# Adaptive-layer-norm block on one core: both normalisations on POOL, bias matmuls over 128 rows, programs without loops

## The chip, the cores and the metric

The kernel runs on one core of a Trainium2 chip. The metric is the device time of one execution in microseconds; the time of a kernel is the median over its runs.

## The reference

The block takes x of 8 batches x 1024 rows x 256 features in fp32 and a conditioning vector c of 8 x 256.

```python
mod = (silu(c) @ wmod)                       # 6 vectors of 256 per batch: sa, ca, ga, sb, cb, gb
ga, gb = sign-kept, magnitude at least 0.25
h = layernorm(x) * (1 + ca) + sa
q, k, v = h @ Wq + bq, h @ Wk + bk, h @ Wv + bv      # 16 heads of 16
q, k = elu(q) + 1, elu(k) + 1                         # linear attention
kv = sum over rows of k^T v ;  out = (q @ kv) / (q . sum(k) + 1e-6)
x = x + ga * (out @ Wo + bo)
h = layernorm(x) * (1 + cb) + sb
hid = h @ W1 + b1                                     # 1024 hidden features
act = relu(hid + coef * sin(theta + 0.1 * hid))       # coef per hidden feature
x = x + gb * (act @ W2 + b2)
```

Both layer norms are over the 256 features: each row is (x - mean) * (var + 1e-5)^(-1/2).

## The kernel before, in words

**Tiling.** A batch of 1024 rows is held as 128 partitions x 8 row tiles of 256 features. Four row tiles are a group of 512 rows; there are 16 groups, two per batch. Weights and moving operands of the large products are split into a high and a low part (fp32r), and every product is made of three matmuls (`passes`, L1021 to L1023: high x high, high x low, low x high), with 512 or 256 columns each.

**Stages of a group.** Group H is normalised (a): DVE takes statistics (`stats_a`), POOL makes rstd from the variance (`rstd_a`, with a power, L374), DVE applies mean and rstd (`apply_a`, L767, four row tiles of 256 into xn_a), TensorE transposes (`transpose_a`), ACT and DVE evacuate as high and low parts times 1 + ca (`hT_high`, `hT_low`). `project` (L1039) makes q, k and v of a row tile: six matmuls of 512 columns into a bank of Q, a bias matmul (L1051: weights ones of 2 x 128, moving operand two rows of 512, the high and low part of the bias), six of 256 columns into V. ACT and DVE form elu + 1 (`negative_part`, `exps`, `positive_part`), POOL adds (`add_exp_k`, `add_exp_q`), `sum_kv` accumulates k^T v over a batch. Then per batch: `read_kv` on DVE, `turn_kv` and `m_products` on TensorE. For group J: q is scaled by its normaliser (`q_times_ksum`, `normaliser`, `q_scale`), transposed (`transpose_q`, L1098), `attention_out` multiplies with the merged matrix (a bias matmul of two rows first, L1109), DVE adds x (`add_x`). Normalisation b follows in the same way: `stats_b` on DVE, `rstd_b` on POOL (power, L381), `apply_b` on DVE (L846, xn_b), `transpose_h` (L1122), `h2_high`, `h2_low`. For group G the ffn runs in eight steps f of 128 hidden features: `ffn_up`, ACT's `turns` (the sine's argument as an integer number of turns), DVE's `fraction`, ACT's `sine`, DVE's `add_sine` (L867), POOL's `add_bias` (L414), ACT's `act_high`, DVE's `act_low` (L873), `ffn_down` (three steps behind; at f = 0 two bias matmuls of two rows, L1149). `gate_out` and `residual` (L422) end the group.

**Order.** There is no planner: each engine's program is written out by hand, with semaphores between them, and every engine works strictly in the order of its program. A function `window(b, g, ...)` on each engine holds the eight ffn steps of group G = 2b + g, and places between them the steps of group J = G + 1 (attention's output, normalisation b) and of group H = G + 4 (normalisation a, projections). Before the windows, a start part brings four groups to that point. `windows` (L208) writes out the two windows of batch 0, then a hardware loop (`Fori`) of batches 1 to 5, then the windows of batches 6 and 7. In the loop, waits are against registers (`stand_wait`, L220). The last four windows have no group H; there J's steps stand one ffn step later (`late`).

In a window with both J and H the order around the change is:

- DVE: f = 0 stats_a; f = 1 add_sine, fraction, act_low, **apply_a**; f = 2 add_x, add_sine, fraction, act_low, gate_out, add_x, cur_b copy (L832) and first half of stats_b; f = 3 second half of stats_b; f = 4 hT_low, **apply_b**, add_sine, fraction, act_low, (read_kv where g = 0), h2_low.
- POOL: f = 0 rstd_a; f = 1 add_exp_k, add_bias; f = 3 residual, rstd_b, add_bias; f = 4 add_exp_q; f = 5 q_times_ksum; f = 7 q_scale.
- TensorE: f = 0 transpose_q; f = 1 and 2 attention_out; f = 3 ffn_down with the b2 bias pair, transpose_a; f = 4 transpose_h; f = 5 turn_kv (g = 0), projection 0; f = 6 projections 1 and 2; f = 7 projection 3.

SP issues all loads and stores of x, and per batch the small rows of biases (two rows of 512: `load_qk_rows`, `load_o_rows`) and gates. The per-batch constants lie in `cst`; DVE copies the part for the current batch into cur_a (L750), cur_b (L832) and cur_f (L890), so that looped code has a fixed address.

Of the kernel before, what the change touches and what calls it, by code (L numbers as in the profile page):

```python
# [6 lines left out]
F32 = mybir.dt.float32  # L7
F32R = mybir.dt.float32r
# [5 lines left out]
P = 128  # L14
# [4 lines left out]
TPG = 4  # L19
# [18 lines left out]
def adaln_block(nc, x, Wq, bq, Wk, bk, Wv, bv, Wo, bo, W1, b1, theta, w_re, w_im, W2, b2, c, wmod, out):  # L38
# [24 lines left out]
    with ctx:  # L63
# [17 lines left out]
        ones2 = sb("ones2", [2, P], F32R)  # L81
        b2_rows = sb("b2_rows", [2, 2 * D], F32R)
# [4 lines left out]
        cur_f = sb("cur_f", [P, 2, CF])  # L87
        cur_a = sb("cur_a", [P, 2, DC])
        cur_b = sb("cur_b", [P, 2, DC])
# [66 lines left out]
        b2h = qk_rows[:, 1, :]  # L156
# [9 lines left out]
        def sem(name):  # L166
# [9 lines left out]
        bias_mm, b1_mm, rows_s, b2hi_s, b2_s = (sem(n) for n in ("bias_mm", "b1_mm", "rows_s", "b2hi_s", "b2_s"))  # L176
        fixed_s, wqkv_hi_s, wqkv_lo_s, w1_hi_s, w1_lo_s, w2_hi_s, w2_lo_s = (
# [6 lines left out]
        cura_s, stat_a, aggr_a, ve_a_s, rs_a_s, xn_a_s = (  # L184
            sem(n) for n in ("cura_s", "stat_a", "aggr_a", "ve_a_s", "rs_a_s", "xn_a_s"))
# [9 lines left out]
        curb_s, stat_b, aggr_b, ve_b_s, rs_b_s, xn_b_s = (  # L195
            sem(n) for n in ("curb_s", "stat_b", "aggr_b", "ve_b_s", "rs_b_s", "xn_b_s"))
        tr_h, h2_hi_s, h2_lo_s = sem("tr_h"), sem("h2_hi_s"), sem("h2_lo_s")

        curf_s, f1_mm, y_s, fr_s, sn_s, t_s, tb_s, ahi_s, alo_s, f2_mm = (
            sem(n) for n in ("curf_s", "f1_mm", "y_s", "fr_s", "sn_s", "t_s", "tb_s", "ahi_s", "alo_s", "f2_mm"))  # L200
# [19 lines left out]
        def stand_wait(eng, held, s, value):  # L220


            if not isinstance(value, int):
                eng.reg_mov(held, value)
                eng.wait_ge(consts, CONSTS)
                eng.wait_ge(s, held)
            else:
                eng.wait_ge(s, value)

        def is_first(b, g):  # L230
            return isinstance(b, int) and b == 0 and g == 0
# [15 lines left out]
        def do_next(b, g):  # L247

            return not isinstance(b, int) or b * GPB + g + 2 < GROUPS

        def is_last(b):
            return isinstance(b, int) and b == BATCH - 1
# [3 lines left out]
        def _(sp):  # L256
# [12 lines left out]
            def load_qk_rows(b):  # L269

                sp.dma_start(qk_rows[:, b % 2, :].bitcast(F32), split_rows[b, :, 0:QK]).then_inc(qk_rows_in, 16)

            def load_o_rows(b):
                sp.dma_start(o_rows[:, :].bitcast(F32), split_rows[b, :, QK:QK + 2 * D]).then_inc(o_rows_in, 16)
# [18 lines left out]
            sp.wait_ge(b2_s, 2)  # L293
            sp.wait_ge(rows_out, 80)
# [51 lines left out]
        def _(gp):  # L346
            held = gp.alloc_register("held")
# [19 lines left out]
            assert made[0] == CONSTS  # L367

            def rstd_a(H):

                stand_wait(gp, held, aggr_a, TPG * H + TPG)
# [19 lines left out]
            def add_exp_q(H, b, g):  # L391

                for pair in range(2):
                    t = slice(2 * pair, 2 * pair + 2)
                    place = q_ring[:, b % 2, g * TPG + 2 * pair:g * TPG + 2 * pair + 2, :]
                    stand_wait(gp, held, qpos_s, TPG * H + 2 * pair + 2)
# [928 lines left out]
```

## Time and profile before

| | us |
|---|---|
| median of 3 runs | 809.47 (809.08 to 813.97) |
| profiled execution, its own time | 812.51 |
| span of the profiled execution | 810.8 |
| TensorE (PE) busy | 745.8 (92%) |
| its weight loads (PEld) busy | 611.9 |
| DVE busy | 608.1 (75%) |
| ACT busy | 431.8 |
| POOL busy | 351.0 |
| mean granted TensorE clock | 0.987 of 2.4 GHz |

The rows come from one profiled execution. Times in them are us from the span's start. A matmul's duration includes its passage through the array, so that neighbours overlap: the pace of TensorE is read from the distance of two starts, not from durations. A row with x8 merges eight instructions. A bracket at a row's end gives the engine's idle time before it and the work that released it.

### The profile page before, as it was taken

What the parts mean: (1) busy time and instruction counts of PE and PEld (TensorE: products, weight loads), DVE (VectorE), ACT (ScalarE), POOL (GpSimd) and SP (SyncE); (2) the same over time, 40 slices, a digit from 0 to 9 for tenths busy, and PEclk for the clock granted to TensorE, in tenths of its full rate; (3) what the DMA queues carried; (4) which work ended last, traced back from release to release, by engine and by line L of the source; (5) the groups of instructions that cost most, each with busy time, mean ns of one, the idle gap of its engine ahead of it and who ended that gap; (6) DMA issues with size and microseconds to landing.
All of it is one profiled execution on the core that took longest, in us unless ns stands there. A gap on an engine that the chain in (4) does not pass through costs nothing.

```text
span 810.8 us, 13122 instructions
## 1 busy us (share of the span) xinstructions
PE 745.8 (92%) x4267; PEld 611.9 (75%) x4267; DVE 608.1 (75%) x1232; ACT 431.8 (53%) x682; POOL 351.0 (43%) x451
## 2 busy tenths in 40 slices
PE   6998879999999998999989999999989999898995
PEld 4676657888777786878878787787868777887785
DVE  4855778696868769686886968687796866877774
ACT  1524365655646574565646556465645656546463
POOL 2033435363534534344554535355343445445332
PEclk9979999999999999999999999999999999999999
DMA  5350000000200002000020002000000000000000
GB/s 184 109 176 2 12 2 1 14 28 0 83 3 15 27 0 84 13 26 0 6 78 13 26 0 84 0 13 26 0 33 13 26 1 33 1 27 2 33 27 26
DMA packets 9907, 25.25 MB, mean 31 GB/s; under 512 B 1026, under 2 KB 6222, under 8 KB 8852
## 3 DMA queue, kind: packets, MB, share of 16 engines
q1 hardware_dynamic: 9740, 24.81, 8.5%
q8 instruction: 17, 0.28, 0.1%
q14 instruction: 14, 0.11, 0.0%
q10 hardware_dynamic: 136, 0.05, 0.0%
HBM read 16.38 MB, written 8.48 MB: 31 GB/s over the span
## 4 chain that ended last, share of the span: by engine, by line
PE 51%; DVE 27%; issue 10%; ACT 5%; POOL 4%; DMA 1%; DVEq 1%; POOLq 0%; SPq 0%; ACTq 0%
PE U L1021 4%; PE U L1023 4%; PE U L1022 4%; DVE xn_a L767 4%; PE Q L1021 4%; PE Y L1021 3%; PE Y L1023 3%; PE Y L1022 3%; PE Q L1023 3%; PE Q L1022 3%; PE V L1021 3%; DVE xn_b L846 3%; DVE a_lo L873 3%; PE Q L1051 3%; DVE wk L860 2%
## 5 line engine op out<-in xcount | busy, mean ns | idle before, releaser
L1021 PE MATMUL Y<-w_hi,a_hi 128*128 128x256 f32 x512 | 150.8, 295 | 2.4 <-DVE a_lo L873 2.4
L860 DVE SCALAR_TENSOR_TENSOR wk<-U,nt 128x512 f32<-128x512 f32 x128 | 87.7, 685 | 79.3 <-ACT nt L548 79.0
L414 POOL TENSOR_SCALAR wk<-wk,cur_f 128x512 f32<-128x512 f32 x128 | 89.8, 702 | 129.8 <-DVE wk L867 129.7
L1023 PE MATMUL Y<-w_hi,a_lo 128*128 128x256 f32 x512 | 144.6, 282 | 0.0
L1022 PE MATMUL Y<-w_lo,a_hi 128*128 128x256 f32 x512 | 144.5, 282 | 0.0
L548 ACT ACTIVATE nt<-U,cur_f 128x512 int32<-128x512 f32 x128 | 87.8, 686 | 98.9 <-PE U L1023 97.2
L873 DVE SCALAR_TENSOR_TENSOR a_lo<-wk,a_hi 128x512 fp32r<-128x512 f32 x128 | 108.9, 851 | 28.3 <-ACT a_hi L562 28.3
L1021 PE MATMUL U<-h_hi,w_hi 128*128 128x512 f32 x256 | 108.8, 425 | 3.0 <-DVE h_lo L852 1.9
L554 ACT ACTIVATE wk<-wk,cur_f 128x512 f32<-128x512 f32 x128 | 92.3, 721 | 31.7 <-DVE wk L860 31.6
L867 DVE SCALAR_TENSOR_TENSOR wk<-wk,gcoef,U 128x512 f32<-128x512 f32 x128 | 93.9, 733 | 18.4 <-ACT wk L554 18.1
L1021 PEld LDWEIGHTS Y<-w_hi,a_hi 128*128 128x128 f32 x512 | 96.6, 189 | 12.6 <-issue 5.8
L502 ACT ACTIVATE er<-Q 128x512 f32<-128x512 f32 x64 | 38.1, 598 | 126.6 <-PE Q L1051 104.1
L1022 PE MATMUL U<-h_lo,w_hi 128*128 128x512 f32 x256 | 101.1, 395 | 0.0
L1023 PE MATMUL U<-h_hi,w_lo 128*128 128x512 f32 x256 | 101.0, 395 | 0.0
L1022 PEld LDWEIGHTS Y<-w_lo,a_hi 128*128 128x128 f32 x512 | 96.4, 188 | 3.2
L1023 PEld LDWEIGHTS Y<-w_hi,a_lo 128*128 128x128 f32 x512 | 96.5, 189 | 0.0
L562 ACT ACTIVATE a_hi<-wk 128x512 fp32r<-128x512 f32 x128 | 79.7, 623 | 24.6 <-POOL wk L414 24.6
L389 POOL TENSOR_TENSOR kf<-kf,er 128x512 f32<-128x512 f32 x32 | 44.5, 1395 | 72.8 <-ACT er L508 72.3
L242 POOL TENSOR_TENSOR qp<-q_ring,rno 128x256 f32<-128x256 f32 x60 | 36.5, 640 | 87.9 <-DVE rno L820 87.9
L422 POOL TENSOR_TENSOR xr<-zv,xr 128x256 f32 (+1 forms) x64 | 45.8, 742 | 34.8 <-DVE zv L884 34.8
L236 POOL TENSOR_TENSOR qp<-q_ring,kvT_ks 128x256 f32<-128x256 f32 x60 | 48.7, 842 | 23.3 <-ACT kvT_ks L527 14.5
L1023 PEld LDWEIGHTS U<-h_hi,w_lo 128*128 128x128 f32 x256 | 48.3, 189 | 11.1
(184 smaller groups left out, 1549.5 us busy)
## 6 DMA issues: line engine op xcount, KB each, us to landing
xr<-in_L_attn_x SPq DMA_DIRECT2D x8, 1024.0 KB, 4.8
out<-xr SPq DMA_DIRECT2D x16, 512.0 KB, 2.6
stage<-in_L_ffn_W SPq DMA_DIRECT2D x2, 1024.0 KB, 5.3
q_ring<-in_L_wmod SPq DMA_DIRECT2D x1, 1536.0 KB, 6.2
ga_b<-full_rows SPq DMA_DIRECT2D x8, 128.0 KB, 2.7
bv_b<-full_rows SPq DMA_DIRECT2D x8, 128.0 KB, 3.0
gb_b<-full_rows SPq DMA_DIRECT2D x8, 128.0 KB, 2.9
stage<-in_L_attn_Wq SPq DMA_DIRECT2D x1, 256.0 KB, 9.0
```

The source lines that it names most:

```text
L236: eng.tensor_tensor(qp[:, t, :], q_ring[:, b % 2, g * TPG + t, :], kvT_ks[:, D:2 * D], ALU.mult).then_inc(q_mul, 1)
L414: gp.tensor_scalar(wk[:, f % 4, :], wk[:, f % 4, :], 1.0, cur_f[:, g, FC + f:FC + f + 1], ALU.mult, ALU.add).then_inc(tb_s, 1)
L422: gp.tensor_tensor(place, zv[:, t, :], place, ALU.add).then_inc(y_out, 1)
L548: act.activation(turns_i[:, f % 2, :], U[f % 2][:, :], ACT.Identity, scale=0.1 / TURN, bias=cur_f[:, g, f:f + 1]).then_inc(y_s, 1)
L554: act.activation(wk[:, f % 4, :], wk[:, f % 4, :], ACT.Sin, scale=SIN_SCALE, bias=cur_f[:, g, 2 * FC + f:2 * FC + f + 1]).then_inc(sn_s, 1)
L562: act.activation(a_hi[:, f % 2, :], wk[:, f % 4, :], ACT.Relu).then_inc(ahi_s, 1)
L860: dve.scalar_tensor_tensor(out=wk[:, f % 4, :], in0=U[f % 2][:, :], scalar=0.1 / TURN, in1=turns_i[:, f % 2, :], op0=ALU.mult, op1=ALU.sub ...
L867: dve.scalar_tensor_tensor(out=wk[:, f % 4, :], in0=wk[:, f % 4, :], scalar=gcoef[:, f:f + 1], in1=U[f % 2][:, :], op0=ALU.mult, op1=ALU.a ...
L873: dve.scalar_tensor_tensor(out=a_lo[:, f % 2, :], in0=wk[:, f % 4, :], scalar=0.0, in1=a_hi[:, f % 2, :].bitcast(F32), op0=ALU.max, op1=AL ...
L1021: pe.matmul(out, a[0], b[0], start=first, stop=False)
L1022: pe.matmul(out, a[0], b[1], start=False, stop=False)
L1023: return pe.matmul(out, a[1], b[0], start=False, stop=last)
```

## The change

1. `apply_a` and `apply_b` of the windows move from DVE to POOL: `apply_a` behind `add_bias` of f = 1, `apply_b` right behind `rstd_b`. The start part keeps them on DVE.
2. The bias matmuls of `project` (batches 1 to 7), `attention_out` and `ffn_down` run over 128 rows: ones of 128 x 128, and row tensors of 128 partitions of which 126 are zero. POOL clears these once at the start.
3. No hardware loop: all 16 windows are written out on every engine, SP too; waits are against constants. The copies cur_a, cur_b and cur_f go, and `cst` is read in place.
4. Waits on TensorE for free PSUM banks are kept in a table (`take`, `freed`): each use waits for the last reader of that bank. `project` of row tile 0 so waits for h2_lo of one bank, where it waited for both. Some waits against overwriting are added, for work of a group or more earlier.

```diff
-        ones2 = sb("ones2", [2, P], F32R)
-        b2_rows = sb("b2_rows", [2, 2 * D], F32R)
+        ones_r = sb("ones_r", [P, P], F32R)
+        b2_rows = sb("b2_rows", [P, 2 * D], F32R)
...
-        qk_rows = sb("qk_rows", [2, 2, QK], F32R)
-        o_rows = sb("o_rows", [2, 2 * D], F32R)
+        qk_rows = sb("qk_rows", [P, 2, QK], F32R)
+        o_rows = sb("o_rows", [P, 2 * D], F32R)
...
-        def windows(eng, window):
-
-            for g in range(GPB):
-                window(0, g, True, True, True)
-            with eng.Fori(1, BATCH - LEAD) as b:
-                for g in range(GPB):
-                    window(b, g, True, True, True)
-            for b in range(BATCH - LEAD, BATCH):
+        def windows(window):
+
+            for b in range(BATCH):
                 for g in range(GPB):
                     G = b * GPB + g
-                    window(b, g, False, G + 1 < GROUPS, G <= LAST_KV)
+                    window(b, g, G + AHEAD < GROUPS, G + 1 < GROUPS, G <= LAST_KV)
...
+            gp.memset(qk_rows[:, :, :].bitcast(F32), 0.0).then_inc(zero_s, 1)
+            gp.memset(b2_rows[:, :].bitcast(F32), 0.0).then_inc(zero_s, 1)
+            gp.memset(o_rows[:, :].bitcast(F32), 0.0).then_inc(zero_s, 1)
...
             def rstd_b(J):
 
-                stand_wait(gp, held, aggr_b, TPG * J + TPG)
+                gp.wait_ge(aggr_b, TPG * J + TPG)
+                if J:
+                    gp.wait_ge(xn_b_s, TPG * J)
                 gp.tensor_scalar(ve_b[:, :], mv_b[:, :, 1], 1.0, LN_EPS, ALU.mult, ALU.add).then_inc(ve_b_s, 1)
                 gp.wait_ge(ve_b_s, J + 1)
                 gp.tensor_tensor(rs_b[:, :], ve_b[:, :], expo[:, :], ALU.pow).then_inc(rs_b_s, 1)
+
+            def apply_a(H, b, g):
+
+                gp.wait_ge(rs_a_s, H + 1)
+                gp.wait_ge(tr_a, 2 * H)
+                for t in range(TPG):
+                    gp.tensor_scalar(xn_a[:, t, :], xr[:, b % XR, g * TPG + t, :], mv_a[:, t, 0:1],
+                                     rs_a[:, t:t + 1], ALU.subtract, ALU.mult).then_inc(xn_a_s, 1)
+
+            def apply_b(J, b, g):
+
+                gp.wait_ge(rs_b_s, J + 1)
+                gp.wait_ge(tr_h, 2 * J)
+                for t in range(TPG):
+                    gp.tensor_scalar(xn_b[:, t, :], xr[:, b % XR, g * TPG + t, :], mv_b[:, t, 0:1],
+                                     rs_b[:, t:t + 1], ALU.subtract, ALU.mult).then_inc(xn_b_s, 1)
...
                     if f == 3 + late and do_b:
                         rstd_b(J)
+                    if f == 3 + late and do_b:
+                        apply_b(J, bj, gj)
                     if f == 1 and do_kv:
                         add_exp_k(H - 1)
                     if f > 0:
-                        add_bias(c - 1, g, f - 1)
+                        add_bias(c - 1, f - 1)
                     elif not first:
-                        add_bias(c - 1, 1 - g, FC - 1)
+                        add_bias(c - 1, FC - 1)
                     if f == 7 and do_b and do_next(b, g):
                         q_scale(J + 1, b + 1, g)
                     if f == 0 and do_a:
                         rstd_a(H)
+                    if f == 1 and do_a:
+                        apply_a(H, b + LEAD, g)
...
@@ vector
-                    if f == 4 + late and do_b:
-                        apply_b(J, bj, gj)
...
-                        scale_a(bh, g)
                         stats_a(H, bh, g)
...
-                    if f == 1 and do_a:
-                        apply_a(H, bh, g)
...
-                    if f == 5 and not (is_last(b) and g == 1):
-                        take_constants(bj, gj)
...
@@ tensor
+            freed = {}
+
+            def take(bank):
+
+                if bank in freed:
+                    pe.wait_ge(*freed[bank])
...
             def project(H, t, b, h=hT):
 
                 sl = slice(t * P, (t + 1) * P)
+                if t == 0:
+                    pe.wait_ge(hT_lo_s, 2 * H + 2)
+                take(t % 2)
+                freed[t % 2] = (kpos_s, TPG * H + t + 1)
...
-                    last = pe.matmul(Q[t % 2][:, :], ones2[:, :], qk_rows[:, b % 2, :], start=False, stop=True)
+                    pe.wait_ge(qk_rows_in, 16 * b)
+                    last = pe.matmul(Q[t % 2][:, :], ones_r[:, :], qk_rows[:, b % 2, :], start=False, stop=True)
                 last.then_inc(qk_mm, 1)
+                if t % 2 == 0:
+                    take("V")
+                    freed["V"] = (v_s, 2 * H + t // 2 + 1)
...
-                pe.matmul(o[:, :], ones2[:, :], o_rows[:, :], start=True, stop=False)
+                if banks is not Y:
+                    bank = (0, "V")[pair]
+                    take(bank)
+                    freed[bank] = (x1_s, 2 * J + pair + 1)
+                pe.matmul(o[:, :], ones_r[:, :], o_rows[:, :], start=True, stop=False)
...
                     if f == 5 and do_a:
-                        pe.wait_ge(qk_rows_in, 16 * (b + LEAD))
-                        pe.wait_ge(h2_lo_s, 2 * J + 2)
-                        pe.wait_ge(x1_s, 2 * J + 2)
                         project(H, 0, bh)
```

## Rows read from the trace of the kernel before

**Rows 1.** Sum of TensorE's waits: who for whom: us in total, times, longest.

```profile
PE Q L1122 <- DVE xn_b L846: 20.4, 15, 2.3
PE KV L1076 <- DVE kvm L800: 6.5, 6, 1.1
PE Q L1021 <- issue: 2.9, 6, 0.5
```

**Rows 2.** Timeline of TensorE, transposes of xn_b: start us, us, what.

```profile
127.15 1.06 PE L1122 MATMUL Q<-ident,xn_b 128*128 128x128 f32 x8 [0.46 <-DVE xn_b L846]
175.56 1.06 PE L1122 MATMUL Q<-ident,xn_b 128*128 128x128 f32 x8 [0.86 <-DVE xn_b L846]
...
221.03 1.06 PE L1122 MATMUL Q<-ident,xn_b 128*128 128x128 f32 x8 [1.30 <-DVE xn_b L846]
270.01 1.06 PE L1122 MATMUL Q<-ident,xn_b 128*128 128x128 f32 x8 [1.27 <-DVE xn_b L846]
...
364.44 1.06 PE L1122 MATMUL Q<-ident,xn_b 128*128 128x128 f32 x8 [1.28 <-DVE xn_b L846]
```

**Rows 3.** Timeline of DVE, steps f = 1 to 4 of one window.

```profile
349.56 2.70 DVE L767 TENSOR_SCALAR xn_a<-xr,mv_a,rs_a 128x256 f32 x4
...
352.78 0.73 DVE L867 SCALAR_TENSOR_TENSOR wk<-wk,gcoef,U 128x512 f32<-128x512 f32 x1
...
356.63 0.54 DVE L832 COPY cur_b<-cst 128x2 f32 x1
...
362.52 1.76 DVE L846 TENSOR_SCALAR xn_b<-xr,mv_b,rs_b 128x256 f32 x4 [0.20 <-POOL rs_b L381]
```

**Rows 4.** Timeline of TensorE around a projection's bias matmul (one of 56).

```profile
369.09 0.40 PE L1022 MATMUL Q<-wqkv_lo,hT_hi 128*128 128x512 f32 x1
369.33 0.40 PE L1023 MATMUL Q<-wqkv_hi,hT_lo 128*128 128x512 f32 x1
369.66 0.49 PE L1051 MATMUL Q<-qk_rows,ones 2*128 x1
370.08 0.39 PE L1021 MATMUL V<-wqkv_hi,hT_hi 128*128 128x256 f32 x1
370.30 0.28 PE L1022 MATMUL V<-wqkv_lo,hT_hi 128*128 128x256 f32 x1
370.42 0.28 PE L1023 MATMUL V<-wqkv_hi,hT_lo 128*128 128x256 f32 x1
```

**Rows 5.** Timeline of TensorE around the attention's and the b2 biases.

```profile
345.89 0.18 PEld L1109 LDWEIGHTS Q<-o_rows,ones 2*128 2x128 f32 x1
345.89 0.50 PE L1109 MATMUL Q<-o_rows,ones 2*128 2x512 f32 x1
346.32 1.99 PE L1113 MATMUL Q<-mg,qT 128*128 128x256 f32 x8
...
356.26 0.69 PE L1149 MATMUL Y<-b_rows,ones 2*128 2x512 f32 x2 [0.47 <-DVE zv L884]
356.88 0.39 PE L1021 MATMUL Y<-w_hi,a_hi 128*128 128x256 f32 x1
```

**Rows 6.** Timeline of ACT: the sine of step 1.

```profile
350.59 0.72 ACT L554 ACTIVATE wk<-wk,cur_f 128x512 f32<-128x512 f32 x1
```

**Rows 7.** POOL: timeline behind the power; then the page's groups (busy, mean ns).

```profile
362.49 0.69 POOL L414 TENSOR_SCALAR wk<-wk,cur_f 128x512 f32<-128x512 f32 x1
...
L414 POOL TENSOR_SCALAR wk<-wk,cur_f 128x512 f32<-128x512 f32 x128 | 89.8, 702 | 129.8 <-DVE wk L867 129.7
...
L422 POOL TENSOR_TENSOR xr<-zv,xr 128x256 f32 (+1 forms) x64 | 45.8, 742 | 34.8 <-DVE zv L884 34.8
```

**Rows 8.** Timeline of POOL and TensorE at a window's end.

```profile
384.87 2.37 POOL L242 TENSOR_TENSOR qp<-q_ring,rno 128x256 f32<-128x256 f32 x4 [6.80 <-DVE rno L820]
387.55 1.04 PE L1098 MATMUL Q<-ident,qp 128*128 128x128 f32 x8
```

**Rows 9.** Timeline of POOL at the start: first rstd.

```profile
12.54 0.20 POOL L372 TENSOR_SCALAR ve_a<-mv_a 128x4 f32<-128x4 f32 x1 [9.49 <-DVE mv_a L759]
```

More of the change, by code:

```diff
@@ L247, in do_next @@
         def do_next(b, g):
-            return not isinstance(b, int) or b * GPB + g + 2 < GROUPS
+            return b * GPB + g + 2 < GROUPS
         def is_last(b):
-            return isinstance(b, int) and b == BATCH - 1
+            return b == BATCH - 1
         @block.sync
@@ L464, in window @@
                         add_exp_q(H - 1, b + LEAD - 1 if g == 0 else b + LEAD, 1 - g)
-            windows(gp, window)
-            add_bias(GROUPS * FC - 1, 1, FC - 1)
+            windows(window)
+            add_bias(GROUPS * FC - 1, FC - 1)
             residual(GROUPS - 1, BATCH - 1, 1)
@@ L510, in copy_v @@
             def copy_v(H, pair):
-                first = isinstance(H, int) and H == 0
+                first = H == 0
                 act.wait_ge(v_mm, 2 * H + pair + 1)
@@ L632, in window @@
                         h2_high(J, 1, 1 - g)
-                    sine(c, g, f)
+                    sine(c, f)
                     if f == 5 and g == 0 and not is_last(b):
                         copy_prep(b + 1, J)
-            windows(act, window)
+            windows(window)
             act_high(GROUPS * FC - 2, FC - 2, False)
@@ L643, in _ @@
         def _(dve):
-            held = dve.alloc_register("held")
             chain = [0]
@@ L763, in apply_a @@
                 dve.wait_ge(rs_a_s, H + 1)
-                if not (isinstance(H, int) and H == 0):
+                if H:
                     dve.wait_ge(tr_a, 2 * H)
@@ L804, in gate_m @@
                 dve.wait_ge(m_mm, b + 1)
-                if not (isinstance(b, int) and b == 0):
+                if b:
                     dve.wait_ge(o_mm, 2 * GPB * b)
@@ L842, in apply_b @@
                 dve.wait_ge(rs_b_s, J + 1)
-                if not (isinstance(J, int) and J == 0):
+                if J:
                     dve.wait_ge(tr_h, 2 * J)
@@ L880, in gate_out @@
                 dve.wait_ge(gb_in, 16 * b + 16)
-                if not (isinstance(G, int) and G == 0):
+                if G:
                     dve.wait_ge(y_out, TPG * G)
@@ L1058, in project, with sum_kv @@
                     last.then_inc(v_mm, 1)
-            def sum_kv(H, pair, start, stop):
+            def sum_kv(H, pair):
                 pe.wait_ge(k_s, 2 * H + pair + 1)
                 pe.wait_ge(v_s, 2 * H + pair + 1)
+                start, stop = H % GPB == 0 and pair == 0, H % GPB == GPB - 1 and pair == 1
+                if start and H:
+                    pe.wait_ge(mg_s, H // GPB)
                 for t in (2 * pair, 2 * pair + 1):
@@ L1130, in ffn_up @@
                     pe.wait_ge(h2_lo_s, 2 * G + 2)
-                if not (isinstance(c, int) and c < 2):
+                if c >= 2:
                     pe.wait_ge(t_s, c - 1)
@@ L1145, in ffn_down @@
                 if f == 0:
-                    if not (isinstance(G, int) and G == 0):
+                    if G:
                         pe.wait_ge(z_s, 2 * G)
                     for p in range(2):
-                        pe.matmul(Y[p][:, :], ones2[:, :], b2_rows[:, :], start=True, stop=False)
+                        pe.matmul(Y[p][:, :], ones_r[:, :], b2_rows[:, :], start=True, stop=False)
                 for t in range(TPG):
```

196 lines of the change are left out of this document (90 added, 106 removed).

## The prediction

> **What bounds the kernel now.** I read the busy times first, then the sum of waits, then one window in order of time. TensorE is busy for 745.8 of 810.8 us, and its waits are few and named: 15 of at most 2.3 us for the second normalisation, 6 for the masked KV, 6 unnamed ones after it [rows 1]. So the kernel is TensorE's stream with one tie per window, the transposes of xn_b. Here the reader is to see that TensorE stood for 1.28 us and started 0.16 us after DVE's last xn_b ended (362.52 + 1.76 = 364.28 against 364.44) [rows 2, 3]. From that tie to the next one TensorE runs almost without a gap; ahead of it DVE's chain (ffn steps f = 0 to 3) decides. A change therefore counts in two ways: by TensorE's pace behind the tie, by DVE's and POOL's chain ahead of it.
>
> **Bias matmuls.** In a projection the starts lie 0.24 us apart for 512 columns (369.09 to 369.33) and 0.12 for 256 (370.30 to 370.42). Around the two-row bias matmul they are 0.33, 0.42 and 0.22: from 369.33 to 370.30 there are 0.97 us, where two of 0.235 and one of 0.12 would be 0.59 [rows 4]. Excess 0.38 us. Its weight load starts together with it (both 345.89), not behind the matmul before it: the array is emptied on the way in, and again on the way out [rows 5]. Over 128 rows the bias has the shape of its neighbours, and I take the whole excess as gone. For the attention's bias the exit costs 0.43 - 0.235 = 0.20, with the same 0.09 on the way in: 0.29, twice a window. The b2 pair takes 0.62 instead of 0.47 (356.26 to 356.88), and with 0.10 behind it I take 0.25 [rows 5].
> No row shows a 128-row bias matmul. Bounds: gain nothing (the drain has another cause), or all 0.38; I take 0.38, since every neighbour of 128 rows keeps the 0.24.
> The Trainium skill, "TensorE: Matmul & The Clock Gate", section "Why this matters for your kernels", says that a single matmul over 32 rows takes the same time as one over 128, so by it nothing would be won; "TensorEngine Tiling (Array Packing)", section "Tiling Modes", says that changing the tiling mode drains the engine, and the 0.33 and 0.42 agree with that one. By the first the sum would be 23 us smaller; this is a rival below.
>
> **Normalisation a leaves DVE.** DVE spends 2.70 us on it at f = 1 (349.56) and only then adds x, and adds the sine at 352.78. Without it the sine would be ready first at 350.59 + 0.72 = 351.31 on ACT, behind ACT's own table loads [rows 3, 6]. So 352.78 - 351.35 = 1.43 us are won, not 2.70. Then DVE no longer copies cur_b, 0.54 us long in the same chain, some 0.46 of it a step [rows 3]. Everything up to the statistics of b comes 1.89 us earlier. What might hold it: ffn step 3 and the last down-product of the group before come 0.58 us earlier through the two attention biases; the outputs are gated by DVE in its own order. I find no wait in this stretch that would take it back.
> POOL now does the four xn_a behind its add at f = 1. Its next bias add is delayed by some 0.1 us at most against today, for its sine comes earlier too, and ACT asks for it only behind the turns of step 3, one product of TensorE later: it costs nothing. If that cover were gone, it would be 1.6 us a window.
>
> **Normalisation b moves to POOL.** POOL ends the power at 362.49 [rows 7]. Before, DVE took over and TensorE started at 364.44, 1.95 us later. POOL's price for 128x256 with two operands per partition has no row. Nearest is its tensor_scalar over 512 elements, mean 0.70 us: half is 0.35. The upper bound is its two-input operation over 256, 0.74 us [rows 7]. It is the same kind as the first, so I take 0.40 each (half, and a little for each start). Then, with 0.08 allowed for POOL's wait on itself and 0.16 to TensorE as today, 0.08 + 4 x 0.40 + 0.16 = 1.84: 0.11 us less than now.
> So the tie comes 1.89 + 0.11 = 2.0 us earlier. TensorE itself, released from 0.47 us for zv, 0.58 and 0.25 for biases, would be there at 364.44 - 1.28 - 1.30 = 361.86; it still waits 0.6 us, and POOL sets the time.
> Behind the four, in POOL's order, stands the bias add of step 2, which now starts 1.6 us later relative to the power. ACT's a_hi, DVE's a_lo and TensorE's down-product hang on it: 362.28 (the last xn_b) + 0.69 + 0.1 + 0.62 + 0.1 + 0.68 gives 364.5, and TensorE asks for it some 2.3 us behind the tie at 362.44 (eight transposes and six matmuls of 512 columns), that is 364.7. Just hidden. In the 6 windows with a KV product, DVE reads KV behind a_lo and TensorE already waits for it 1.1 us: there a_lo is 0.3 us later relative to the tie, -1.8 us in all. The 6 unnamed waits, 2.9 us, are for both halves of h2_lo; the new waits ask for the first half alone: +2.9 [rows 1].
>
> **The rest.** At the window's end POOL scales q until 384.87 + 2.37 = 387.24 and TensorE transposes it at 387.55 [rows 8]. With one projection bias faster, TensorE comes at 387.17 and waits until 387.40: 0.23 lost in the 6 windows without KV work, -1.4. Loops: two ties lie 48.41 us apart in the unrolled first batch and 48.98 in the loop [rows 2]; the next interval is 45.47 and includes an entry to the loop. No jump costs that I can tell from the waits, so I take 0; below 0 it reaches 5 x 0.57 = 2.9 us of gain. Three clears on POOL over 2048 elements are at most 2.8 us at the add's rate, ahead of a wait of 9.49 us for the first statistics [rows 9]; without that cover they would delay the start by as much. The copies of constants elsewhere stand where DVE waits for ACT: nothing. Row loads still move two rows each.
>
> **Sum**, against the profiled run's own 812.5 us:
> - the tie, 12 windows with a group ahead: 12 x 2.0 = 24.0
> - projection biases behind it: 48 x 0.38 = 18.2
> - KV windows: 2.9 - 1.8 = 1.1; q's scaling -1.4
> - 3 late windows without group a: 0.58 + 0.25 as TensorE leads there, no DVE gain: 2.6
> - start: 8 two-row biases, 3.0 at most, partly behind POOL: 2.0; a copy in the chain 0.2; last b2 pair 0.3
> Together 47.0, which gives 765.5. The profiled run stands 3.0 us above the median of the runs, so the median becomes **762.5**, in round numbers 763.
>
> **Rivals.**
> A, the forecast: 763. Chance 0.65.
> B, POOL is slow at it, 0.74 us each. Against: its one-input rate. For: DVE and POOL work at once here, and DVE's own xn_a took 0.68 a piece in the mean of this window [rows 3]. The tie comes 4 x 0.34 = 1.36 us later, 15 times: +20, 783. Chance 0.13.
> C, the height of the bias does not matter: the 18.2, 2.0, 0.3 and 2.6 fall away, the tie's 24.0 stays, for POOL sets it. 763 + 23 = 786. Chance 0.12.
> D, slower than before: POOL, in order, becomes the bound at the tie. Every 0.1 us above 0.40 for one xn_b costs 0.4 us a window. The whole gain, 47 / 15 = 3.1 us a window, is eaten from 0.40 + 0.78 = 1.18 us each. At 1.5 us it would be 15 x 4.4 = 66 - 47 = 19 above now, 828. For it speaks only that POOL and DVE slow one another; against it that POOL's 128 adds, most beside a busy DVE, mean 0.70. Chance 0.04.
> E, the change does less than it says: TensorE's stream absorbs the tie's gain, since another link (ACT's table loads at f = 1, the h2 halves) comes late by as much. With half of 24.0 and all of 18.2 it is 775, in the range. Chance 0.06.
>
> **How the numbers follow.** Low end: 763 less 2.9 for the loops, 1.0 for the rest of the start, 3.0 if POOL needs 0.35, and 5 for a tie that TensorE reaches and sets itself: 751. High end: C's 786 with a little for a slower start: 787. A, E and nearly all of B and C lie in it. About 1% is what a measurement can tell from no change. Faster by over 1%: A, B, C, E, less a little for what I overlooked, 0.92; same 0.03; slower 0.05, D and as yet unseen.
>
> **What would show it.** The bias rows of TensorE near 395 ns and starts 0.24 apart right and left of them (else C). POOL's xn_b at 0.40 us each (else B or D). The tie's wait on TensorE near 0.6 us, released by POOL. DVE's sine add at f = 1 right behind ACT's sine. Intervals of some 45.5 and 42 us between ties. Wrong it would be by a wait of TensorE on a_lo at step 2 (POOL's add late) or on POOL's qp of over 0.3 us.

## The result, and the profile after

The changed kernel takes 862.07 us (median of 4 runs, 859.55 to 864.79) against 810.13 us; ratio 1.063, 95% interval 1.058 to 1.068. It is slower, where 763 us were forecast. The profiled execution took 859.55 us, with a span of 857.8. The ratio of each experiment below is to the kernel before in the runs taken beside it (their medians lie at 812 to 814 us), executions in a slower state of the chip left out.

The page: busy times, and the granted clock in 40 slices of the span.

```profile
PE 742.0 (87%) x4267; PEld 646.0 (75%) x4267; DVE 572.1 (67%) x1076; ACT 432.8 (50%) x682; POOL 487.6 (57%) x562
...
PEclk9989798989899898999989999998989999998899
```

DVE lost 36 us of work, as intended, but POOL gained 137. TensorE has the same 4267 matmuls, and idles 116 us instead of 65. The sum of waits names the place (who for whom: us in total, times, longest):

```profile
ACT a_hi L580 <- POOL wk L421: 135.2, 30, 8.3
DVE a_lo L895 <- ACT a_hi L580: 123.7, 42, 6.5
...
PE Q L1155 <- POOL xn_b L387: 79.2, 15, 5.6
```

The tie of [rows 1, 2] is still the tie, but its 15 waits grew from 20.4 to 79.2 us. One window on POOL, in order of time (start us, us):

```profile
367.76 5.37 POOL L379 TENSOR_SCALAR xn_a<-xr,mv_a,rs_a 128x256 f32<-128x256 f32 x4
373.13 0.69 POOL L421 TENSOR_SCALAR wk<-wk,cst 128x512 f32<-128x512 f32 x1
...
379.60 4.84 POOL L387 TENSOR_SCALAR xn_b<-xr,mv_b,rs_b 128x256 f32<-128x256 f32 x4
384.43 1.37 POOL L421 TENSOR_SCALAR wk<-wk,cst 128x512 f32<-128x512 f32 x2
385.77 2.52 POOL L404 TENSOR_TENSOR q_ring<-q_ring,er 128x512 f32<-128x512 f32 x2
```

Four tiles of xn_b take 4.84 us, 1.2 us each, where 0.40 each was put into the sum, and DVE had needed 1.76 for all four [rows 3]. The last row, the addition of elu(q)'s two parts, has two tensors as inputs; it matters further down.

TensorE's timeline, one window from the transposes of q to the next:

```profile
358.43 1.03 PE L1124 MATMUL Q<-ident,qp 128*128 128x128 f32 x8
...
371.14 0.62 PE L1182 MATMUL Y<-b_rows,ones_r 128*128 128x512 f32 x2
...
384.50 1.97 PE L1155 MATMUL Q<-ident,xn_b 128*128 128x128 f32 x8 [5.61 <-POOL xn_b L387]
...
387.12 0.63 PE L1030 MATMUL U<-h_hi,w_lo 128*128 128x512 f32 x1
...
408.62 1.10 PE L1124 MATMUL Q<-ident,qp 128*128 128x128 f32 x8
```

These three marks cut every window into segments that all kernels share: from the transposes of q to the b2 bias (the front), from there to the transposes of xn_b (the tie's segment), and from the tie to the next transposes of q (behind the tie). Here they are 12.71, 13.36 and 24.12 us. Before the change the answering window had 14.16 (342.10 to 356.26), 8.18 (to 364.44) and 23.11 (to 387.55) [rows 2, 5, 8]; it begins with this row of the kernel before:

```profile
342.10 1.03 PE L1098 MATMUL Q<-ident,qp 128*128 128x128 f32 x8
```

So the front did win 1.4 us; the tie's segment lost 5.2, and behind the tie there is 1.0 of loss where 1.5 of gain was forecast. This window is one of the 4 (of 12) with the longest tie's segment; in 7 others it is 12.3 us, a loss of 4.1.

Behind the tie the clock fell. The busy times of two stretches of 7 us (engines in the order PE, PEld, DVE, ACT, POOL; then the granted clock):

```profile
384.00:391.00 7.00, 6.50 (x27) 5.48 (x28) 5.18 (x5) 3.71 (x6) 4.38 (x6) 0.60 0.01 2
391.00:398.00 7.00, 7.00 (x42) 6.18 (x41) 4.61 (x9) 4.00 (x7) 4.54 (x6) 1.00 0.00 0
```

After 5.6 us without a matmul TensorE runs at 1.2 GHz (matmuls of 512 columns in 0.63 us, their starts 0.43 apart, where at 2.4 GHz it is 0.24) before it is back at 2.4. Before the change the granted clock is 1.00 in every stretch from 118 to 668 us of the span. Whether this costs anything is asked below.

The bias matmuls, over 128 rows, did what was forecast:

```profile
340.92 0.40 PE L1030 MATMUL Q<-wqkv_hi,hT_lo 128*128 128x512 f32 x1
341.16 0.40 PE L1068 MATMUL Q<-qk_rows,ones_r 128*128 128x512 f32 x1
341.39 0.28 PE L1028 MATMUL V<-wqkv_hi,hT_hi 128*128 128x256 f32 x1
341.51 0.28 PE L1029 MATMUL V<-wqkv_lo,hT_hi 128*128 128x256 f32 x1
```

Starts are 0.24, 0.23 and 0.12 us apart, 0.59 in all, where there were 0.97 [rows 4].

### The profile page after: what moved, and what is told of

Read it like the earlier page. It is cut to its first block and busy times, and to the rows that moved or that the text cites. A ratio compares the mean times of both kernels' runs of the same rounds, so it can differ in the third digit from the quotient of the medians.

```text
span 857.8 us, 11842 instructions
## 1 busy us (share of the span) xinstructions
PE 742.0 (87%) x4267; PEld 646.0 (75%) x4267; DVE 572.1 (67%) x1076; ACT 432.8 (50%) x682; POOL 487.6 (57%) x562
## 5 line engine op out<-in xcount | busy, mean ns | idle before, releaser
L895 DVE SCALAR_TENSOR_TENSOR a_lo<-wk,a_hi 128x512 fp32r<-128x512 f32 x128 | 147.2, 1150 | 123.7 <-ACT a_hi L580 123.7
L421 POOL TENSOR_SCALAR wk<-wk,cst 128x512 f32<-128x512 f32 x128 | 89.7, 704 | 98.4 <-DVE wk L889 98.4
L566 ACT ACTIVATE nt<-U,cst 128x512 int32<-128x512 f32 x128 | 87.9, 687 | 113.2 <-PE U L1030 111.5
L1028 PE MATMUL U<-h_hi,w_hi 128*128 128x512 f32 x256 | 116.7, 456 | 4.2 <-DVE wk L889 2.3
L1029 PE MATMUL U<-h_lo,w_hi 128*128 128x512 f32 x256 | 108.0, 422 | 0.0
L1030 PE MATMUL U<-h_hi,w_lo 128*128 128x512 f32 x256 | 107.8, 421 | 0.0
L572 ACT ACTIVATE wk<-wk,cst 128x512 f32<-128x512 f32 x128 | 92.1, 719 | 16.6 <-DVE wk L882 16.3
L1155 PE MATMUL Q<-ident,xn_b 128*128 128x128 f32 x120 | 28.7, 418 | 79.2 <-POOL xn_b L387 79.2
L1155 PEld LDWEIGHTS Q<-ident,xn_b 128*128 128x128 f32 x120 | 22.8, 218 | 82.2 <-POOL xn_b L387 82.2
L387 POOL TENSOR_SCALAR xn_b<-xr,mv_b,rs_b 128x256 f32<-128x256 f32 x60 | 72.6, 1224 | 1.6
```

Of the source, the lines that this page charges most:

```text
L387: gp.tensor_scalar(xn_b[:, t, :], xr[:, b % XR, g * TPG + t, :], mv_b[:, t, 0:1], rs_b[:, t:t + 1], ALU.subtract, ALU.mult).then_inc(xn_b_ ...
L421: gp.tensor_scalar(wk[:, f % 4, :], wk[:, f % 4, :], 1.0, cst[:, c // FC // GPB, FC + f:FC + f + 1], ALU.mult, ALU.add).then_inc(tb_s, 1)
L566: act.activation(turns_i[:, f % 2, :], U[f % 2][:, :], ACT.Identity, scale=0.1 / TURN, bias=cst[:, c // FC // GPB, f:f + 1]).then_inc(y_s, 1)
L572: act.activation(wk[:, f % 4, :], wk[:, f % 4, :], ACT.Sin, scale=SIN_SCALE, bias=cst[:, c // FC // GPB, 2 * FC + f:2 * FC + f + 1]).then_ ...
L895: dve.scalar_tensor_tensor(out=a_lo[:, f % 2, :], in0=wk[:, f % 4, :], scalar=0.0, in1=a_hi[:, f % 2, :].bitcast(F32), op0=ALU.max, op1=AL ...
L1028: pe.matmul(out, a[0], b[0], start=first, stop=False)
```

## The experiments

**1 and 2. Which part of the change costs?** The first kernel puts both normalisations back on DVE, the second also cuts the bias matmuls to two rows.

```diff
@@ e1_dve: POOL
-                    if f == 3 + late and do_b:
-                        apply_b(J, bj, gj)
-                    if f == 1 and do_a:
-                        apply_a(H, b + LEAD, g)
@@ DVE, in their old places
+                    if f == 1 and do_a:
+                        apply_a(H, bh, g)
+                    if f == 4 + late and do_b:
+                        apply_b(J, bj, gj)
@@ e2_loops_out: in addition, in all three places
-                    last = pe.matmul(Q[t % 2][:, :], ones_r[:, :], qk_rows[:, b % 2, :], start=False, stop=True)
+                    last = pe.matmul(Q[t % 2][:, :], ones_r[0:2, :], qk_rows[0:2, b % 2, :], start=False, stop=True)
```

> The changed kernel with both normalisations put back on DVE; 128-row biases and programs without loops stay. Theory (POOL takes 1.22 us for each 128x256 tile, and this alone, with the TensorE clock that falls in the wait it makes, turns the gain into a loss): the biases and the shorter DVE chain show alone, 48 x 0.38 = 18 us, 2 to 3 us for the start, about 15 x 0.5 for the copy of cur_b and 1 to 4 for waits and loops, 775 to 785 us, granted clock back near 0.987. Rival (written-out programs or the new waits cost time too): above 800 us.

> The same with the bias matmuls over two rows again (weights and moving operand cut to the first two partitions): left of the change are the programs without loops, the constants read in place and the new waits. Theory: 797 to 804 us, and its distance to the run with 128-row biases is the worth of the biases, some 20 to 23 us. Rival (the height of a matmul does not matter): no distance between the two. Second rival (written-out programs cost): above 812 us.

Measured: 779.63 us, ratio to before 0.961 (0.955 to 0.966), and 803.83 us, ratio 0.991 (0.987 to 0.994). The move to POOL alone is thus worth 82 us of loss. The bias matmuls are worth 24 us, and what is left, programs without loops, constants in place and the new waits, is worth 1% of gain taken together; whether one of the three costs something that the others win back was not tested. Both times lie in the expected ranges. One window of the first kernel:

```profile
418.84 1.04 PE L1124 MATMUL Q<-ident,qp 128*128 128x128 f32 x8
432.93 0.71 PE L1182 MATMUL Y<-b_rows,ones_r 128*128 128x512 f32 x2 [0.95 <-DVE zv L902]
440.43 1.09 PE L1155 MATMUL Q<-ident,xn_b 128*128 128x128 f32 x8 [0.75 <-DVE xn_b L864]
...
462.05 1.09 PE L1124 MATMUL Q<-ident,qp 128*128 128x128 f32 x8
```

Its segments are 14.09, 7.50 and 21.62 us: the tie's segment is 0.68 shorter than before the change, and the last one 1.49, which is four projection biases at 0.37 us each.

**3 and 12. What does POOL's operation cost, and why?** Groups of POOL operations stand behind the changed kernel's last one, with DVE at rest.

```diff
             residual(GROUPS - 1, BATCH - 1, 1)
+            for t in range(4):
+                gp.tensor_scalar(er[:, t, 0:256], stage[:, 0:256], mv_a[:, t, 0:1], rs_a[:, t:t + 1], ALU.subtract, ALU.mult)
+            for t in range(4):
+                gp.tensor_scalar(er[:, t, 256:512], stage[:, 0:256], 1.0, mv_a[:, t, 0:1], ALU.mult, ALU.add)
...
```

> The changed kernel with extra POOL operations behind its last one, when all other engines stand: tensor_scalar of 128x256 in fp32, four of each form: subtract and multiply by two per-partition operands; multiply by a constant and add one per-partition operand; multiply and add with two per-partition operands; subtract a per-partition operand and multiply by a constant; two constants; multiply by a per-partition operand and add a constant; and two tiles of 128x512 of the first form. Only the profile counts. Theory (two per-partition operands are what costs): the two forms with both take 1.2 us, all with one or none about 0.38. Rival 1 (subtract as the first operation costs): every form with subtract takes 1.2 us. Rival 2 (contention with DVE at the tie): all are about 0.4 us here. The 128x512 tiles: 2.4 us if the price goes by the element.

Source view of each group (duration in ns: min/median/max, first and last start):

```profile
L483 POOL TENSOR_SCALAR er<-stage,mv_a,rs_a x4: 1222/1225/1227, 852.2 to 855.8; 128x256 f32<-128x256 f32 x4
L485 POOL TENSOR_SCALAR er<-stage,mv_a x4: 489/490/492, 857.0 to 858.4; 128x256 f32<-128x256 f32 x4
L487 POOL TENSOR_SCALAR kf<-stage,rs_a,mv_a x4: 569/570/572, 858.9 to 860.5; 128x256 f32<-128x256 f32 x4
L489 POOL TENSOR_SCALAR xn_a<-stage,mv_a x4: 1156/1160/1164, 861.0 to 864.4; 128x256 f32<-128x256 f32 x4
L491 POOL TENSOR_SCALAR xn_b<-stage x4: 1089/1090/1092, 865.5 to 868.6; 128x256 f32<-128x256 f32 x4
L495 POOL TENSOR_SCALAR qT<-stage,mv_a,rs_a x2: 2095/2096/2098, 871.5 to 873.6; 128x512 f32<-128x512 f32 x2
```

In the order of the rows: subtract and multiply by two per-partition operands; multiply by 1.0 and add one; multiply and add two; subtract one and multiply by a constant; subtract and multiply with two constants; the first form over 512 elements. (Multiply by one per-partition operand and add a constant took 506 ns.) My theory of two per-partition operands fell at once: multiply and add with two takes 0.57 us, subtract and multiply with none takes 1.09. Contention fell too: 1.22 us with DVE at rest. Two theories were left: that subtract costs wherever it stands, or that only multiply followed by add is quick.

> The changed kernel with seven further groups of POOL operations behind its last one, tensor_scalar over 128x256 in fp32, four of each: add and multiply with two per-partition operands; multiply and subtract with two; multiply and add with two (0.57 us before); subtract one per-partition operand, no second operation; multiply by one, no second operation; multiply and multiply with two; and two tiles of 128x512 of multiply and add. Only the profile counts. The first prices said that neither the number of per-partition operands nor contention explains 1.22 us: every form that began with subtract took 1.09 to 1.22 us, even with two constants. Theory (subtract is what costs, in either place): add-multiply and multiply-multiply near 0.57, multiply-subtract and subtract alone 1.1 us or more. Rival (only multiply followed by add has a quick way, any other pair is slow): add-multiply, multiply-multiply and multiply-subtract all near 1.2 us.

```profile
L483 POOL TENSOR_SCALAR er<-stage,mv_a,rs_a x4: 553/553/556, 859.1 to 860.7; 128x256 f32<-128x256 f32 x4
L485 POOL TENSOR_SCALAR er<-stage,rs_a,mv_a x4: 1218/1219/1228, 861.2 to 864.8; 128x256 f32<-128x256 f32 x4
L489 POOL TENSOR_SCALAR xn_a<-stage,mv_a x4: 917/922/930, 868.2 to 870.9; 128x256 f32<-128x256 f32 x4
L491 POOL TENSOR_SCALAR xn_b<-stage,rs_a x4: 922/922/927, 871.8 to 874.5; 128x256 f32<-128x256 f32 x4
L493 POOL TENSOR_SCALAR qp<-stage,rs_a,mv_a x4: 547/554/555, 875.4 to 877.0; 128x256 f32<-128x256 f32 x4
```

Add-multiply (L483) and multiply-multiply (L493) are quick at 0.55 us, multiply-subtract (L485) is slow at 1.22. Among pairs, then, subtract is what costs, in either place, and the second theory is refuted. The first did not foresee that one operation alone takes 0.92 us, and multiply no less than subtract: a single operation is slower than a quick pair. By these prices the changed kernel could have said add and multiply with a negated mean; no run has that in the kernel.

**4, 8 and 10. What does the lower clock cost?** One kernel has 20 matmuls of 512 columns more ahead of TensorE's wait at the tie (unused results, and for them the waits for the two banks move forward), one has POOL's bias add of step 2 ahead of normalisation b, one has both.

```diff
@@ e4_fill, e10_order_fill: transpose_h
+                if banks is Q:
+                    take(0)
+                    take(1)
+                    for i in range(FILL):
+                        pe.matmul(Q[i % 2][:, :], wqkv_hi[:, 0, 0:P], w1_hi[:, 0, 0:512], start=True, stop=True)
                 pe.wait_ge(xn_b_s, TPG * J + TPG)
...
-                        take(ch)
@@ e8_order, e10_order_fill: POOL
-                    if f == 3 + late and do_b:
-                        apply_b(J, bj, gj)
...
                         add_bias(c - 1, FC - 1)
+                    if f == 3 + late and do_b:
+                        apply_b(J, bj, gj)
```

> The changed kernel with 20 extra matmuls of 128 rows x 512 columns (about 4.7 us at full clock) ahead of TensorE's wait for xn_b, into the two banks that the transposes then overwrite; their results are not used. Theory (the wait of 5.3 us makes the granted clock fall to 1.2 GHz for some 6.8 us behind it, which costs about 3.4 us a window): the wait's end stays where POOL sets it, the clock stays near 0.98, and the time falls by some 35 to 48 us to 815 to 827 us. Rival (the fall of the clock is not due to that wait, or POOL's chain decides all of the window): no gain, or a loss.

> The changed kernel with one thing exchanged in POOL's program: at ffn step 3 the bias add of step 2 stands ahead of normalisation b, as it stood before the change, no longer behind it. The tie comes 0.7 us later, but a_hi and a_lo of step 2 no longer wait for the four xn_b. Theory (behind the tie TensorE runs into the chain POOL add, a_hi, a_lo, which is why a full clock there won nothing): 10 to 30 us faster than the changed kernel's 862. Rival (the tie alone is what costs): 5 to 12 us slower.

> The changed kernel with both of the earlier single edits: the bias add of step 2 ahead of normalisation b on POOL, and 20 extra matmuls (unused results) ahead of TensorE's wait for xn_b. Alone, each won nothing (868 and 867.5 us). Theory (behind the tie two limits of nearly the same length lie over one another, half clock and the chain POOL add, a_hi, a_lo, so that removing one shows the other): together the segment from the tie to the transposes of q shrinks from 23.8 and 25.5 us towards the 21.6 and 24.5 of the kernel without either, and the time falls to 840 to 850 us. Rival (a third limit): above 860 us.

Measured: 867.51 us with the filling (ratio 1.069, 1.063 to 1.076), 868.04 with the other order (1.070, 1.064 to 1.076), 837.49 with both (1.030, 1.026 to 1.035). Both single edits missed what their theories said (815 to 827 us, and 10 to 30 us of gain), and their rivals held. The filling did keep the clock (0.967 in the mean, against 0.928), and won nothing. TensorE's timeline with it:

```profile
386.64 4.82 PE L1154 MATMUL Q<-w_hi,wqkv_hi 128*128 128x512 f32 x20 [0.64 <-DVE hT_lo L792]
391.62 1.09 PE L1160 MATMUL Q<-ident,xn_b 128*128 128x128 f32 x8 [0.16 <-POOL xn_b L388]
...
396.01 0.39 PE L1029 MATMUL Y<-w_hi,a_hi 128*128 128x256 f32 x1 [1.91 <-DVE a_lo L896]
...
415.39 1.09 PE L1125 MATMUL Q<-ident,qp 128*128 128x128 f32 x8
```

At full clock it arrives at the down-product early and stands 1.91 us for a_lo, which stands behind ACT's a_hi and POOL's add, which stands behind xn_b; the segment behind the tie is 23.77 us. With the other order alone the answering segment is 23.72, at half clock. With both:

```profile
378.54 1.09 PE L1160 MATMUL Q<-ident,xn_b 128*128 128x128 f32 x8 [0.81 <-POOL xn_b L388]
...
400.13 1.09 PE L1125 MATMUL Q<-ident,qp 128*128 128x128 f32 x8
```

21.59 us, as in the kernel with both on DVE. Two limits of 2.1 us lay over one another in this window: each hid the other. Taking away both won 30 us over either alone, 25 over the changed kernel, which has the tie 0.7 us earlier. The time of 837 is just under the 840 expected.

The limit beside the clock has a part that the order alone does not name. The a_lo of step 2 in the changed kernel, and in the kernel with both edits:

```profile
385.82 3.01 DVE L895 SCALAR_TENSOR_TENSOR a_lo<-wk,a_hi 128x512 fp32r<-128x512 f32 x1 [5.18 <-ACT a_hi L580]
374.28 0.69 DVE L896 SCALAR_TENSOR_TENSOR a_lo<-wk,a_hi 128x512 fp32r<-128x512 f32 x1 [0.26 <-ACT a_hi L581]
```

In the changed kernel a_lo becomes free just as POOL, behind its adds, begins the two-input q_ring addition (385.77, 2.52 us), and it ends 0.54 us after that addition. It takes 3.0 us in all 12 such windows, and in all 12 of experiments 4, 6 and 7. In experiment 4 it starts at 392.94; with 0.69 us instead of 3.01 it would be done at 393.6, before TensorE asks at 394.1. By this estimate the order costs mainly because it brings a_lo beside POOL's two-input addition. No run separates the two.

**5 and 6. Which of the two moves?**

```diff
@@ e5_a_pool: only b back on DVE. POOL
-                    if f == 3 + late and do_b:
-                        apply_b(J, bj, gj)
@@ DVE
+                    if f == 4 + late and do_b:
+                        apply_b(J, bj, gj)
@@ e6_b_pool: only a back on DVE. POOL
-                    if f == 1 and do_a:
-                        apply_a(H, b + LEAD, g)
@@ DVE
+                    if f == 1 and do_a:
+                        apply_a(H, bh, g)
```

> The changed kernel with normalisation b back on DVE and a on POOL as changed (four operations of 1.22 us each, 4.9 us, ahead of the bias add of ffn step 1). Theory (the loss sits in b's chain; a's 4.9 us on POOL delay the add of step 1 by some 2 us, less than the 1.43 us that DVE wins plus its slack): within 8 us of the 779.6 of the kernel with both on DVE. Rival (POOL's order behind a is a chain of its own): 795 us or more, with a wait of DVE's a_lo on ACT's a_hi on POOL's add at step 1 that shifts the tie.

> The changed kernel with normalisation a back on DVE and b on POOL as changed. Theory (b's chain is the larger part): POOL's four take 4.9 us where DVE took 1.76 and a hand-over, the tie comes 3.2 us later 15 times and the bias add of step 2 behind it 4.9 us later relative to the power: 825 to 845 us. Rival (a's move makes the loss): within 10 us of 779.6.

Measured: 796.74 us with a alone on POOL (ratio 0.982, 0.976 to 0.987), 849.93 with b alone (1.047, 1.041 to 1.052). Both moves lose against 779.63: b's 70 us, a's 17. Together that is 87, against 82 measured for both at once. For b the theory held, 5 us above its range; for a it fell (within 8 us of 779.6), and its rival held (795 us or more): a on POOL has a chain of its own. In the kernel with a on POOL:

```profile
336.24 1.03 PE L1124 MATMUL Q<-ident,qp 128*128 128x128 f32 x8
348.96 0.63 PE L1182 MATMUL Y<-b_rows,ones_r 128*128 128x512 f32 x2
359.17 1.09 PE L1155 MATMUL Q<-ident,xn_b 128*128 128x128 f32 x8 [2.47 <-DVE xn_b L866]
```

The front is 12.72 us, 1.4 less than with a on DVE, but the tie's segment is 10.21 instead of 7.50. The chain between, here and (last row) in experiment 1:

```profile
351.59 2.81 POOL L429 TENSOR_TENSOR xr<-zv,xr 128x256 f32<-128x256 f32 x4
352.32 2.63 DVE L893 SCALAR_TENSOR_TENSOR a_lo<-wk,a_hi 128x512 fp32r<-128x512 f32 x1 [0.91 <-ACT a_hi L578]
435.47 0.76 DVE L891 SCALAR_TENSOR_TENSOR a_lo<-wk,a_hi 128x512 fp32r<-128x512 f32 x1
```

xn_a takes 5.38 us on POOL in this window and pushes the add of step 1 later; DVE's a_lo waits 0.91 us for it through ACT's a_hi, starts beside POOL's two-input residual and takes 1.87 us longer than in experiment 1. Together that is about the 2.7 us. In the changed kernel the same a_lo takes 2.63 us in the 4 windows with 13.4 us, but 1.25 in the 7 with 12.3, where POOL's residual takes 3.27 instead of 2.81. So one of the two waits for the other; what decides which, no run shows.

**7, 9 and 11. Is it the form, and is there a better kernel?** x times rstd plus (minus mean times rstd), in multiply and add. Experiment 7 has both on POOL so; 9 has only a, with b back on DVE; 11 is 9 with a behind the add of step 1.

```diff
@@ POOL, apply_a; in experiment 7 apply_b in the same way
+                n = H - AHEAD
                 gp.wait_ge(rs_a_s, H + 1)
+                gp.tensor_scalar(mm_a[:, :], mv_a[:, :, 0], -1.0, 0.0, ALU.mult, ALU.add).then_inc(mm_a_s, 1)
+                gp.wait_ge(mm_a_s, n + 1)
+                gp.tensor_tensor(nb_a[:, :], mm_a[:, :], rs_a[:, :], ALU.mult).then_inc(nb_a_s, 1)
+                gp.wait_ge(nb_a_s, n + 1)
                 gp.wait_ge(tr_a, 2 * H)
                 for t in range(TPG):
-                    gp.tensor_scalar(xn_a[:, t, :], xr[:, b % XR, g * TPG + t, :], mv_a[:, t, 0:1],
-                                     rs_a[:, t:t + 1], ALU.subtract, ALU.mult).then_inc(xn_a_s, 1)
+                    gp.tensor_scalar(xn_a[:, t, :], xr[:, b % XR, g * TPG + t, :], rs_a[:, t:t + 1],
+                                     nb_a[:, t:t + 1], ALU.mult, ALU.add).then_inc(xn_a_s, 1)
```

> The changed kernel with both normalisations on POOL in another form: x times rstd plus (minus mean times rstd), multiply and add with two per-partition operands (0.57 us a tile where subtract and multiply take 1.22), and two small operations on 128x4 for the second operand. Theory (the loss is the price of the form with subtract): the chain to the tie is 4 x 0.57 + 0.56 = 2.8 us where DVE's was 1.95, the front wins 1.43 us of DVE, so 775 to 790 us, and the granted clock is near 0.98. Rival (any move of b to POOL loses, by the bias add queued behind it and the two-input operations of DVE and POOL that slow one another): above 812 us.

> The changed kernel with normalisation b on DVE and a on POOL as multiply and add (0.57 us a tile, two small operations before). From the transposes of q to the b2 bias TensorE's segment should stay at the 12.7 us of all kernels with a on POOL (14.1 with a on DVE). Theory (a's 4.9 us on POOL are what lengthens the next segment, from the b2 bias to the transposes of xn_b, from 7.5 to 10.2 us): with 2.9 us instead it is about 8.2, and the time about 772 us, below the 779.6 of both on DVE. Rival (anything between POOL's adds of steps 0 and 1 costs by its presence, since it makes POOL's residual overlap DVE's two-input a_lo): that segment stays above 9 us and the time at 785 to 795.

> As the one with normalisation a on POOL as multiply and add and b on DVE, but a's four operations stand behind POOL's bias add of step 1 (at f = 2), no longer ahead of it, in the time in which POOL waits for the gated output. Theory: the segment from the transposes of q to the b2 bias stays 12.7 us, the next returns to about 7.5, and the time is 12 x 1.4 = 17 us below both on DVE, 762 to 766 us. Rival (POOL's residual is pushed later and delays rstd and the tie): no better than a ahead of the add.

Measured: 807.77 us with both (ratio 0.994, 0.990 to 0.997), 766.54 with a alone (0.945, 0.939 to 0.951), 768.48 with a alone and later (0.948, 0.944 to 0.953). The form alone takes 54 us off the changed kernel, so it is the larger part of the 82 us. Yet b on POOL does not pay even so: 807.77 lies between the two expectations, nearer to the rival's 812 than to the theory's 775 to 790. The source view of xn_b in this kernel:

```profile
L401 POOL TENSOR_SCALAR xn_b<-xr,rs_b,nb_b x60: 557/562/565, 124.9 to 760.1; 128x256 f32<-128x256 f32 x60
```

Four of these and the two small operations still end after what DVE did: the tie's segment is mostly 8.49 us. Behind the tie 25.3 or 23.7 us follow, with 20.4 us of waits of TensorE for a_lo in all; the a_lo behind the tie still takes 3.0 us.

The kernel with a alone is the best one of the study, better than before the change by 5.5% and than both on DVE by 13 us. In the window shown its front is 12.72 us and its tie's segment 7.46 (two windows have 8.2), so both gains are kept, and the rival, that anything between the two adds costs, is refuted: its a_lo at this place takes 0.86 us. Behind the tie there are 21.59 us:

```profile
345.16 1.09 PE L1162 MATMUL Q<-ident,xn_b 128*128 128x128 f32 x8 [0.82 <-DVE xn_b L873]
366.75 1.09 PE L1131 MATMUL Q<-ident,qp 128*128 128x128 f32 x8
```

The time is 5.5 us under the 772 expected. Placing a behind the add brought nothing more; the two are the same within their intervals, and the expected 762 to 766 was missed by 2.5 us.

## Why the prediction was wrong, point by point

**The bias matmuls: right.** Forecast 23 us in all, measured 24 (experiment 2 against 1), 0.38 us at each projection. The height is the cause, and the rival C, that it does not matter, is refuted; that the array is emptied on the way in and out is the reading that fits the distances of the starts [rows 4], which become even at 128 rows. The sentence of the Trainium skill's "TensorE: Matmul & The Clock Gate", section "Why this matters for your kernels", that 32 rows take as long as 128, does not carry over to this bias of 2 rows between neighbours of 128 rows: 494 ns against 397, and 0.97 against 0.59 us of stream. No run here has 32 rows.

**The loops: right.** Taken at 0, with up to 2.9 us of gain. Experiment 2 keeps loops out, constants in place and new waits together: 1% faster than before, 5 to 10 us by its interval, where copy and waits alone had been put at about 9. No cost of written-out programs shows, though it was not measured by itself.

**Normalisation a leaves DVE: the gain right, the cover wrong.** The front became 1.4 us shorter, the 1.43 of the forecast. The step "it costs nothing" failed, because it stood on 1.6 us a window for a. At 4.9 to 5.4 us the cover was gone, and the tie's segment lost 2.7 (experiment 5 against 1), where 1.6 had been named for that case. At 2.7 us and two small operations (experiment 9) the step holds.

**The price of POOL's operation: this is the step that failed.** "It is the same kind as the first, so I take 0.40 each." The row it was taken from is a multiply and add over 512 elements [rows 7]; the new one is a subtract and multiply over 256. It costs 1.22 us, three times the price taken and 0.48 above the upper bound, which should have been no bound: a row of another operation bounded nothing here. Even the halving was off: the row's own form takes 0.49 us over 256 (experiment 3) and 0.70 over 512, an estimated 0.28 us of it fixed. B, at this bound, came to 783, and the range, up to 787 by rival C, had no room for more.

**Rival D was the case, and its price too small.** It named the place (POOL in order at the tie) and the point from which it decides (1.18 us each; measured 1.22). By its arithmetic 1.22 us gives 15 x 4 x 0.82 = 49 us, and the forecast's 47 of gain would be cancelled: 812, no change. Measured are 50 us more. Summed over the segments of the profiled executions, b's own price at the ties is 42 us (experiment 6 against 1), not 49. To it come 24.5 for a's lost cover in the tie's segments (the changed kernel against experiment 6; experiment 5 against 1 has 32 without b). Behind the ties stand 24 more against experiment 1: 2.2 to 2.9 us in the windows without KV work, 0.9 to 1.5 in most of the others. The chain of POOL's add, a_hi and a_lo and the half clock are each long enough alone for that (experiments 4, 8 and 10). Another 4 us lie at the end of the program. The four make 94 of the 99 us by which the time exceeds the forecast. The prediction had called this add "just hidden", with 1.60 us ahead of it, not 4.84, and with 0.68 us for an a_lo that took 3.01; and it did not ask what a wait of TensorE of over 5 us does to its clock.

**The chances.** 0.05 for slower was too little. A, C and E all took the one unmeasured price at 0.40 us, and B moved it only to its bound; no case but D lay beyond that.

## What to carry to other kernels

A price is the price of an operation with its operator pair, not of its instruction: where the trace of before has no row with the same pair and width, leave room in the range and the chances: here 0.40 us was taken from the nearest row, and 1.22 measured. When work moves to an engine that runs in order, price what stands behind it in its queue at the worst price, not the best. When removing one suspect wins nothing, take away two at once before dropping either: behind the tie two limits of equal length hid one another. When an operation moves, look also at which operations of two engines now run side by side: one a_lo took 0.7 us beside POOL's one-input xn_b and 3.0 beside its two-input addition.

## What the runs showed of the hardware

- POOL's tensor_scalar over 128x256 in fp32: 0.49 to 0.57 us for the pairs of multiply and add tried in any order, 1.09 to 1.22 us where one of the two is a subtract, 0.92 us for one operation alone, multiply or subtract. Two per-partition operands cost 0.06 to 0.14 us more than one or none. The Trainium skill's "GPSIMD Engine Reference", section "Engine selection", calls one-input operations roughly line-rate against DVE; here DVE's median for the normalisation of the same tile is 0.41 us (xn_a in the kernel before), so that the quick pairs are near it and subtract and multiply is three times as long. The measurement decides.
- A bias matmul over two rows between matmuls over 128 costs 0.38 us of TensorE's stream more than one over 128 rows of which 126 are zero. The Trainium skill's "TensorEngine Tiling (Array Packing)", section "Tiling Modes", has the rule that a change of tiling mode drains the engine; the difference of 24 us between experiments 1 and 2 agrees with it, without showing that this is the reason.
- A wait of TensorE of 5.6 us was followed by matmuls at 1.2 GHz (0.60 granted over 7 us). Taking the slow stretch away won nothing while the chain beside it was as long (experiment 4); with that chain gone it is worth 2.1 us in the window compared, 23.72 against 21.59 us (experiment 8 against 10).
- DVE's a_lo (two inputs of 128x512) started while a two-input operation ran on POOL: 2.63 us beside the residual, 3.01 beside the q_ring addition, ending 0.54 to 0.55 us after it; the same a_lo took 0.76 us in experiment 1, and 0.69 in experiment 10 beside POOL's one-input xn_b. Where a_lo took 1.25 us beside the residual, the residual took 3.27 us instead of 2.81.
